# Cross-attention with an FP4 feed-forward layer: packing steps, the norm of x, tile loads and five maxima units dealt out anew

**Profile.** How to read it: one execution, slowest core, us unless ns; L and a number is a source line. 1 busy time by engine, 2 the same in 40 slices (tenths; PEclk the granted TensorE clock), 3 DMA queues, 4 the chain that set the end, 5 groups by cost and what they waited for, 6 DMA issues and landing times. The chain is left out here.

```text
span 695.9 us, 9737 instructions; the slowest of 8 cores (686.0 to 695.9 us)
## 1 busy us (share of the span) xinstructions
PE 631.5 (91%) x3151; PEld 520.4 (75%) x3151; DVE 549.6 (79%) x1007; ACT 348.8 (50%) x636; POOL 446.2 (64%) x392
## 2 busy tenths in 40 slices
PE   4899799988697799999999999999998974799997
PEld 4789688867584577777777777777767874799996
DVE  2399899996667788888888998888756989867675
ACT  3443123331215577777777877777874242222221
POOL 2038677734647578877778777777865554865752
PEclk9999999998989999999999999999998997999999
DMA  8778978975788855666666555554212000000001
GB/s 234 226 245 224 338 249 274 331 247 206 220 244 213 177 135 126 141 151 151 150 152 143 128 129 133 130 135 111 69 54 76 1 0 1 0 1 1 2 1 61
DMA packets 63413, 97.62 MB, mean 140 GB/s; under 512 B 6017, under 2 KB 43010, under 8 KB 63362
## 3 DMA queue, kind: packets, MB, share of 16 engines
q1 hardware_dynamic: 61138, 88.34, 46.6%
q0 software_dynamic: 2224, 8.65, 4.8%
HBM read 63.87 MB, written 32.00 MB: 138 GB/s over the span
## 5 line engine op out<-in xcount | busy, mean ns | idle before, releaser
L825 POOL TENSOR_TENSOR att_acc<-att_acc,att_p_hi 128x512 f32<-128x512 f32 x157 | 202.0, 1287 | 42.7 <-ACT att_p_hi L967 24.5
L967 ACT ACTIVATE att_p_hi<-att_s_bank 128x512 fp32r<-128x512 f32 x208 | 125.0, 601 | 70.8 <-PE att_s_bank L885 65.6
L1000 DVE TENSOR_TENSOR att_p_lo<-att_s_bank,att_p_hi 128x512 fp32r<-128x512 f32 x208 | 140.1, 674 | 9.7 <-ACT att_s_bank L969 8.8
L234 DVE TENSOR_REDUCE front_pmax<-att_c_bank 128x1 f32<-128x512 f32 x180 | 120.6, 672 | 9.6 <-PE att_c_bank L224 9.6
L969 ACT ACTIVATE att_s_bank<-att_s_bank 128x512 f32<-128x512 f32 x208 | 124.9, 600 | 0.0
L451 POOL TENSOR_TENSOR proj_a<-proj_a,proj_magic 128x1024 f32<-128x1024 f32 (+1 forms) x19 | 39.9, 2101 | 84.3 <-DVE proj_magic L639 84.2
L507 PE MATMUL proj_obank<-front_arena,proj_w_hi 128*128 128x384 f32 (+2 forms) x224 | 60.1, 350 | 9.1 <-DVE front_stage L672 7.7
L507 PE MATMUL proj_obank<-proj_w_hi,front_arena 128*128 128x512 f32 x208 | 68.2, 406 | 0.0
L884 PE MATMUL att_s_bank<-front_arena 128*128 128x512 f32 x143 | 60.6, 424 | 2.7 <-DMA front_arena<-front_nmax_rows 2.5
L885 PE MATMUL att_s_bank<-front_arena 128*128 128x512 f32 x143 | 57.3, 400 | 0.0
L895 PE MATMUL att_o_bank<-att_p_hi,front_arena 128*128 128x512 f32 x143 | 56.8, 397 | 0.0
(11 more groups left out here) (233 smaller groups left out, 1602.0 us busy)
## 6 DMA issues: line engine op xcount, KB each, us to landing
dram_v_parts<-front_stage SPq DMA_DIRECT2D x26, 512.0 KB, 5.2
front_arena<-dram_k_parts SPq DMA_DIRECT2D x33, 400.5 KB, 6.1
front_arena<-dram_v_parts SPq DMA_DIRECT2D x11, 832.0 KB, 8.8
dram_k_parts<-front_stage SPq DMA_DIRECT2D x16, 384.0 KB, 3.7
proj_a<-in_w_gate_up POOLq DMA_DIRECT2D x11, 512.0 KB, 7.1
front_arena<-dram_q_parts SPq DMA_DIRECT2D x36, 128.0 KB, 6.7
att_val<-dram_v_parts SPq DMA_DIRECT2D x5, 832.0 KB, 8.8
dram_q_parts<-front_stage SPq DMA_DIRECT2D x8, 512.0 KB, 3.5
```

Source lines behind the costliest of these rows:

```text
L234: return self.nc.vector.tensor_reduce(self.pmax[h % 2][:, qt, c:c + 1], bank[:], AX.X, ALU.max)
L825: nc.gpsimd.tensor_tensor(acc[h % 2][:], acc[h % 2][:], p_hi[e % HI_RING][:].bitcast(F32), ALU.add).then_inc(summed, 1)
L967: nc.scalar.activation(p_hi[e % HI_RING][:], s_bank[e % S_RING][:], ACT.Exp, scale=DH ** -0.5).then_inc(hi_made, 1)
L1000: nc.vector.tensor_tensor(p_lo[e % LO_RING][:], s_bank[e % S_RING][:], p_hi[e % HI_RING][:].bitcast(F32), ALU.subtract).then_inc(lo_made, 1)
```

**Timings so far.**

| | before |
|---|---|
| time, median of 3 runs | 701.05 us (lowest 700.59) |
| profiled execution, its own time / span of its slowest core | 697.65 us / 695.9 us |
| TensorE (PE) busy / VectorE (DVE) busy | 631.5 us (91%) / 549.6 us (79%) |
| ScalarE (ACT) busy / GpSimd (POOL) busy | 348.8 us (50%) / 446.2 us (64%) |
| first product of the projections | 8.82 us |
| first unit of head 0 / first score of the attention | 190.52 us / 212.61 us |
| VectorE's reduction for one unit (L234), mean | 672 ns |
| split of weight half 2 on VectorE (L587, at 67.96 us) / of half 5 | 3.93 us / 2.29 us |
| PE in the attention, 300 to 400 us | 98.19 of 100 us busy |

**Task.**

```python
def reference(x, ctx, mask, Wq, bq, Wk, bk, Wv, bv, Wo, bo, w_gate, w_up, w_down):
    # x: (4, 1024, 512), ctx: (4, 1601, 512), 16 heads of 64, FFN width 1408
    q = layernorm(x) @ Wq + bq
    k, v = ctx @ Wk + bk, ctx @ Wv + bv
    a = softmax(where(mask, q @ k.T / 8, -inf))      # per head
    x = x + (a @ v) @ Wo + bo
    # fp4(): blocks of 16 are scaled by max/6 and rounded to the FP4 grid
    gate = fp4(layernorm(x)) @ fp4(w_gate).T
    up = fp4(layernorm(x)) @ fp4(w_up).T
    return x + fp4(silu(gate) * up) @ fp4(w_down).T
```

**Modification.** Four things in the projections and one between them and the attention. The packing steps are dealt out by a count of VectorE's room at each block (7 units beside a key or query-side block of fewer columns, 9 beside others, less 2 for the block and less what other work there takes), from block 6 on, where they were dealt evenly from block 4. The norm of x moves from the second value half to the first; the four transposes stand two blocks apart. GpSimd's first weight pieces are loaded after the first context columns are split, and SyncE loads the third part of the context ahead of the second weight half. GpSimd clears head 0 two pieces before the end of the packing, where it was one, and places the maxima rows of head 0. Five of head 1's units go between the transpose of head 0's maxima and the last query block; the other eight stay beside the first five tiles of the attention. Head 1's keys and values are loaded among the queries, and the bias of the values after head 2's tiles.

```diff
     outs += queries[0:3] + units[0:4] + queries[3:4] + units[4:8] + queries[4:5] + units[8:11] + queries[5:6]
-    outs += units[11:] + queries[6:7] + [("turn_max", 0, 0)] + queries[7:8]
+    outs += units[11:13] + queries[6:7] + [("turn_max", 0, 0)] + units[13:] + queries[7:8]
...
-    beside[first_out[3] + 3].append(("norm", 0))
+    beside[first_out[2] + 4].append(("norm", 0))
     for t in range(XT):
-        beside[first_out[3] + 6 + t].append(("turn", t))
+        beside[first_out[3] + 4 + 2 * t].append(("turn", t))
...
-    LEAD, END = 4, first_out[4] + 2
-    steps_at = [steps[len(steps) * (o - LEAD) // (END - LEAD):len(steps) * (o + 1 - LEAD) // (END - LEAD)]
-                if LEAD <= o < END else [] for o in range(NO)]
+    LEAD, END = 6, first_out[4] + 3
+    DVE_WORK = {"ctx": 6, "w": 8, "norm": 18, "turn": 2}
+    share, debt = [0], 0
+    for o in range(NO):
+        spare = (7 if outs[o][0] in (0, 1) else 9) - 2 - sum(DVE_WORK[what] for what, _ in beside[o]) - debt
+        inside = LEAD <= o < END
+        debt = max(0, -spare) if inside else 0
+        share.append(share[-1] + (max(spare, 0) if inside else 0))
+    steps_at = [steps[len(steps) * share[o] // share[-1]:len(steps) * share[o + 1] // share[-1]] for o in range(NO)]
...
+            load_ctx(2)
             load_w(1)
             sp.dma_start(front.mask_raw[Front.MASK_ROW:Front.MASK_ROW + 1, :], mask).then_inc(front.mask_loaded, 16)
-            load_ctx(2)
             load_ctx(3)
...
+                if outs[o] == queries[4]:
+                    front.load_key_a(sp, 1, front.head(1), k_parts, 1)
+                if outs[o] == queries[6]:
+                    front.load_val(sp, 1, front.head(1), v_parts, 1)
...
+            pool.wait_ge(ctx_lo, DK)
             for i in range(A_RING):
                 load(i)
             for i in range(len(PIECES)):
-                if i == len(PIECES) - 1:
+                if i == len(PIECES) - 2:
                     pool.wait_ge(packed_done, i)
                     pool.wait_ge(made, first_out[4])
                     front.clear(pool, 0, first)
...
             front.clear(pool, 1, front.head(1))
+            pool.wait_ge(o_lo, outs.index(("turn_max", 0, 0)) + 1)
+            front.place_max(pool, 0, first, front.nmax_rows[0], front.first_placed)
...
-            plan[end - len(UNITS) + n if h > 1 else n * end // len(UNITS)].append(("max", h, u))
+            if h > 1:
+                plan[end - len(UNITS) + n].append(("max", h, u))
+            elif n >= Front.EARLY_UNITS:
+                plan[(n - Front.EARLY_UNITS) * end // (len(UNITS) - Front.EARLY_UNITS)].append(("max", h, u))
...
-            front.load_key_a(sp, 1, heads[1], k_parts, 1)
-            load_val(1)
             for i in range(Front.STAGES):
                 sp.wait_ge(front.stored[i], 16 * len(range(i, Front.BLOCKS, Front.STAGES)))
-            sp.dma_start(bv_all, bv.rearrange("(o n) -> o n", o=1).to_broadcast([P, FEATS])).then_inc(bv_loaded, 16)
             for h in range(1, HEADS):
...
+                if h == 1:
+                    sp.dma_start(bv_all, bv.rearrange("(o n) -> o n", o=1).to_broadcast([P, FEATS])
+                                 ).then_inc(bv_loaded, 16)
                 place_max(h)
```

More of the change, by code:

```diff
@@ L142 @@
 class Front:
-    RING, STAGES, CLEARS = 3, 4, 10
+    RING, STAGES, CLEARS, EARLY_UNITS = 3, 4, 10, 5
     BLOCKS = 2 * 4 * (FEATS // 2 // P) + 2 * KT + FEATS // P
@@ L165, in __init__ @@
         self.stored = [m.sem(f"stored{i}") for i in range(self.STAGES)]
-        self.first_query, self.queried, self.cleared, self.mask_loaded = (
-            m.sem(n) for n in ("first_query", "queried", "cleared", "mask_loaded"))
+        self.first_query, self.queried, self.cleared, self.mask_loaded, self.first_placed = (
+            m.sem(n) for n in ("first_query", "queried", "cleared", "mask_loaded", "first_placed"))
     def context(self, part):
@@ L213, in load_val, with placed, place_max @@
         sp.dma_start(tiles.val[:, :, 0:2 * DH].bitcast(F32), src).then_inc(self.v_loaded[par], 16)
-    def place_max(self, sp, par, tiles, rows):
+    def placed(self, h):
+        if h == 0:
+            return self.first_placed, 32
+        return self.max_placed[h % self.RING], 32 * (h // self.RING + (h % self.RING > 0))
+    def place_max(self, sp, par, tiles, rows, done):
         for r in range(2):
             row = tiles.query_b[self.MAX_ROW + r:self.MAX_ROW + r + 1, :].bitcast(F32)
-            sp.dma_start(row.rearrange("r (t q) -> r t q", t=XT), rows[:, r, :]).then_inc(self.max_placed[par], 16)
+            sp.dma_start(row.rearrange("r (t q) -> r t q", t=XT), rows[:, r, :]).then_inc(done, 16)
     def unit_product(self, bank, tiles, unit):
@@ L254, in project @@
     outs += [(j, t, 0) for j in (2, 3) for t in range(KT)]
-    units = [("max", u, 0) for u in Front.UNITS]
+    units = [("max", u, h) for h, n in ((0, len(Front.UNITS)), (1, Front.EARLY_UNITS)) for u in Front.UNITS[:n]]
     queries = [(j, mb, 0) for j in (4, 5) for mb in range(MB)]
     outs += queries[0:3] + units[0:4] + queries[3:4] + units[4:8] + queries[4:5] + units[8:11] + queries[5:6]
-    outs += units[11:] + queries[6:7] + [("turn_max", 0, 0)] + queries[7:8]
+    outs += units[11:13] + queries[6:7] + [("turn_max", 0, 0)] + units[13:] + queries[7:8]
     NO = len(outs)
@@ L403, in _ @@
                     store(o)
-                elif outs[o][0] == "turn_max":
-                    sp.wait_ge(o_lo, o + 1)
-                    front.place_max(sp, 0, first, front.nmax_rows[0])
                 if o == first_out[4] - 1:
@@ L480, in _ @@
                         if i == Front.UNITS[0]:
-                            pe.wait_ge(front.kc_loaded[0], 16)
+                            pe.wait_ge(front.kc_loaded[c], 16)
                             pe.wait_ge(front.first_query, 16)
-                            pe.wait_ge(front.cleared, Front.CLEARS)
-                        front.unit_product(obank[o % OB], first, i).then_inc(made, 1)
+                            pe.wait_ge(front.cleared, Front.CLEARS * (c + 1))
+                            if c == 1:
+                                pe.wait_ge(front.queried, 7 * 16)
+                        front.unit_product(obank[o % OB], front.head(c), i).then_inc(made, 1)
                     else:
@@ L653, in _ @@
                     dve.wait_ge(made, o + 1)
-                    front.unit_max(obank[o % OB], 0, outs[o][1]).then_inc(o_lo, 1)
+                    front.unit_max(obank[o % OB], outs[o][2], outs[o][1]).then_inc(o_lo, 1)
                     if outs[o][1] == Front.UNITS[-1]:
@@ L849, in place_max @@
                 sp.wait_ge(c_freed, use_of("turn_max", h) + 1)
-                front.place_max(sp, h % HEAD_RING, heads[h % HEAD_RING], nmax_rows[h % 2])
-            front.load_key_a(sp, 1, heads[1], k_parts, 1)
-            load_val(1)
+                front.place_max(sp, h % HEAD_RING, heads[h % HEAD_RING], nmax_rows[h % 2], max_placed[h % HEAD_RING])
             for i in range(Front.STAGES):
                 sp.wait_ge(front.stored[i], 16 * len(range(i, Front.BLOCKS, Front.STAGES)))
-            sp.dma_start(bv_all, bv.rearrange("(o n) -> o n", o=1).to_broadcast([P, FEATS])).then_inc(bv_loaded, 16)
             for h in range(1, HEADS):
@@ L879, in scores @@
                     pe.wait_ge(kq_loaded[par], key_a_queries(h))
-                    pe.wait_ge(max_placed[par], 32 * (h // HEAD_RING + 1))
+                    pe.wait_ge(*front.placed(h))
                 if e >= S_RING:
@@ L1009, in shared @@
                     if h >= 2:
-                        dve.wait_ge(max_placed[(h - 2) % HEAD_RING], 32 * ((h - 2) // HEAD_RING + 1))
+                        dve.wait_ge(*front.placed(h - 2))
                     rows = nmax_rows[h % 2]
```

**After the run.** Faster: a run takes 0.95% less time than it did.

The changed kernel takes 692.89 us (median of 12 runs, 691.40 at the lowest) against 700.01 us of the kernel before in the same rounds: the ratio is 0.9905, with a 95% interval from 0.9885 to 0.9925. It is faster by about 7 us; 20 were forecast. The ratio leaves out executions in which one die shows a lower clock, such as one of the kernel before with 750 us and 0.81 to 0.83 on four cores. The profiled execution took 692.63 us, with a span of 690.8 us on its slowest core.

The account below looks back on a forecast made before the run. Up to about 250 us TensorE was taken to set the time, losing only waits. Ended waits of 21.5 us plus 2 from the clock made 23.5, about 678, taken as 680 for returning store waits; range 668 to 692.

Parts of the forecast that it names:

- gains that come back as waits for stores: Whole kernel: part of the 23.5 us was likely to return as store waits, so 680 was taken for about 678.
- The projections: Key and value blocks: 5 us from late evictions, 2 from an earlier start, 4.0 at the transposes; 11 us forecast.
- an earlier start: First products: with the first weight pieces held back they start earlier and run on, 2 us of 9.7.
- Dealing by room ... should save 5: Key blocks: packing dealt by VectorE's room and the earlier third context part save 5 of 7.7 us of late evictions.
- The norm: Transposes of x: the earlier norm removes the 4.0 us wait there.
- The clearing: Before the first unit: clearing before the last two pieces removes most of the 5.4 us wait, say 4.5.
- The handover to the attention: Queries to first score: maxima rows behind five units and a query block save 1.5 of 2.5 us; moved reductions cost about 1.5.
- The start of the attention: First attention tiles: early head 1 loads save 3 of 4.0 us, five reductions fewer on VectorE save 3.
- counter-case: Key blocks already full, only who waits changes; clearing, transposes and handover give about 12 us, 689; within 2% 0.25.
- The clock: After stalls, at 0.91 and 0.83: 20 us at 0.83 lose about 3.4 us; 2 us in all return.

**Why the prediction was wrong.**

The main cause of the small gain is that the change moves work between engines and queues that are full, while its removed waits were counted as if each ended for good. In the projections the full engine is VectorE: more packing in the value blocks made them 5.0 us longer, and with the even dealing put back alone they took 78.7 us for 84.5. From the queries to head 1 it is the DMA queues: with 2.5 MB less to move that stretch took 60.4 us for 66.7. For gains that come back as waits for stores the prediction allowed 2 us. Of some 23 us forecast, 7 came.

**The projections: 11 us forecast, none measured.** The forecast gave 5 us of late evictions to packing dealt by VectorE's room and an earlier context load, 2 to an earlier start and 4.0 to the norm's new place. The median first query product came at 172.4 us before and 173.5 after. The first product came no earlier (8.0 and 8.4 us). From it to the first value product 4.3 us were saved (84.9 to 80.6), and the value blocks took 5.0 more (79.5 to 84.5). The step that failed is "Dealing by room ... should save 5". TensorE's waits for VectorE's late evictions in the key blocks are 6.0 us before and 6.0 after, in the mean of the eight cores. The dealing took 10 of 66 packing steps out of the key blocks and put 8 into the value blocks; the code counts 7 units of room beside a key block and 9 beside every other block, the queries' too. But in the key blocks VectorE's time was not what it seemed: on one core it now idles for 6 of 20 us there (65 to 85 us), 5.8 of them behind ScalarE, which waits for stores, with the DMA engines 0.87 busy at 304 GB/s. And the values had little room: VectorE was busy for 18.62 and 18.96 of 20 us in two stretches of them before, and for 18.93 and 19.24 after. Over the whole of the values its busy time (median of the cores) went from 69.9 of 79.5 us to 79.2 of 84.5. With the even dealing put back alone the values took 78.7 us and the queries began 3.6 us earlier, although the keys took 2.1 us more.

**The norm: 4.0 us forecast, none measured.** The wait at the transposes of x, in the mean of the eight cores, is 4.5 us after 3.6, and a new one of 2.2 follows the norm in the first half. With the norm put back in the second half alone the kernel took the same time, 0.9906 of the kernel before for 0.9905. The step counted a wait as removable by moving its work, without asking whether the engine that ended it had time elsewhere. With the norm left in the first half and the packing dealt evenly, the two waits were 0.5 and 0.9 us: the norm's move ends most of its wait where packing does not fill the values as well. With one of seven packing steps taken away from VectorE, about 17 us of its work, the queries began 5.4 us earlier and the kernel took 0.981 of the time before: less work there helps, where moving it did not.

**The clearing: right for its wait, wrong for the time.** GpSimd's clearing of head 0's tiles, done earlier, was to save 4.5 us ahead of the first unit (a unit is a product and a reduction towards the maxima of the scores). First query product to first unit fell by 5.7 (13.9 to 8.2 us). But first unit to the transpose of the maxima grew by 5.4 (16.1 to 21.5), so that queries to transpose is 29.7 us for 30.0. The clearing had stood beside query stores and tile loads that still had to go; their DMA engines are 0.99 busy from 180 to 200 us. With 2.5 MB less, queries to transpose took 26.4 us, so the bytes are part of that.

**The handover to the attention: forecast as even, 5 us worse.** Saving 1.5 us on the maxima rows and paying 1.5 for five units of head 1 was to come out even. Transpose to first score rose from 5.5 to 10.5 us: the two small row loads, now GpSimd's, land after 6.4 us behind head 1's early tiles, and the end of the projections waits for them. On seven of the eight cores the first score starts 1.34 us after the last row has landed; before, it started 0.9 to 1.0 us after the last eviction. With SyncE placing the rows, transpose to first score took 7.7 us. With head 1's tiles loaded behind head 2's the rows landed in 2.2 us and the first score came 6.1 us earlier, but head 1 then waited 7.6 us on one core, and the kernel took 0.9983 of the time before. That wait was for head 1's own rows, which SyncE issued only after 7.35 us on the load of the value bias, moved directly ahead of them by the change; how much of it the tiles alone would cost is open. The Trainium skill, page "DMA: Bandwidth & Descriptors", section "Queues, rings and completion order", has each DMA engine take the descriptors of one ring in order and go round between rings packet by packet; the query stores that land in 10.4 us behind the tiles and in 5.7 us without them agree.

**The start of the attention: 6 us forecast, 9.1 measured, 4.1 with the handover.** For five units fewer and earlier loads 6 us were forecast; first score to head 2's first unit fell by 9.1 us (19.6 to 10.5), with the wait for head 2's queries gone. No run separates the two causes. As the first score itself comes later, transpose of the maxima to head 2's first unit fell by 4.1 (25.1 to 21.0).

**The whole stretch** from the queries to head 0's output fell from 72.8 to 66.7 us. What is left depends on the bytes: 2.5 MB less made it 60.4 us and the kernel 0.9807 of the time before, and 1 MB more made the kernel 4.4 us slower than the change. The prediction's own counter-case, that DMA engines and VectorE "already fill the key blocks" and only clearing, transposes and handover give about 12 us for 689, came nearest; even there the transposes gave nothing.

**The clock: 2 us forecast as given back.** On the slowest cores it rose from 0.83 to 0.91 from 180 to 200 us, but from 120 to 160 us it now stands at 0.91, after the new stalls; before, another core had 1.00 and 0.95 there. Over the first 240 us the median of the cores is 0.95 in both kernels. No net gain can be shown.

**What to carry to other kernels.**

Before a wait is counted as removable, look whether the engine or queue that ends it has idle time where its work would go, not on average but in that stretch: an engine at 19 of 20 us takes no more, and one that seems full may find itself waiting on stores once work is taken from it. Deal background work to where the engine idles behind something else, even if that stage looks busier. When transfers fill the queues over a whole stretch, a new order can save time there, as it did here with 6.1 us, but several of its gains came back as waits further on; fewer bytes shortened the stretch outright. And look at what one engine issues in order: a load that nobody needs yet can hold up two rows that everyone waits for.

**What the runs showed of the hardware.**

The same split of a weight half, 128 x 2048, took 2.28 us on VectorE alone and 4.45 us when a GpSimd pass had begun 0.10 us ahead of it (timeline of the kernel before, core 0):

```profile
67.87 2.40 POOL L453 TENSOR_TENSOR kept_gu_grid<-proj_a,proj_magic 128x1024 bf16<-128x1024 f32 x1
...
40.93 2.28 DVE L587 TENSOR_TENSOR proj_w_lo<-proj_wraw,proj_w_hi 128x2048 fp32r<-128x2048 f32 x1
67.97 4.45 DVE L587 TENSOR_TENSOR proj_w_lo<-proj_wraw,proj_w_hi 128x2048 fp32r<-128x2048 f32 x1
```

The GpSimd pass ends at 70.27 us, and 2.28 us more is 72.55; the split ended at 72.42. In the changed kernel, core 0, it is the other way round: a split from 61.41 us takes 2.55, and GpSimd's pass from 61.88 us 4.36 in place of 2.41. The Trainium skill, page "SBUF — State Buffer", section "SBUF: two separate sides", says that the two engines share a port pair as an exclusive lock, which a VectorE operation with two SBUF inputs, like this split, contends for with a GpSimd operation that reads SBUF, and that whoever starts first keeps it for the whole instruction; the trace agrees. So a count of VectorE's work in instructions, as the change uses, is off by up to 2.2 us for one split, depending on GpSimd's phase.

SyncE's issue of the same load, the value bias, took 0.35 to 1.05 us on the eight cores of the kernel before, 3.2 to 5.0 in the changed kernel, where it stands behind head 2's tiles, and 7.35 to 7.76 with head 1's tiles ahead of it as well. With only 16 of its columns loaded, in the run with 2.5 MB less, it still took 3.0 to 5.8 us, so its own bytes do not explain it. What SyncE issues next waits for as long.
